# A delta-rule scan of 256 steps, written out instead of looped on the engines

**Profiler page.** The page is one execution under the profiler, slowest core; times in us unless marked ns, Lnnn a source line. Parts: engine busy times, 40 slices in busy tenths (PEclk is TensorE's granted clock), DMA queues, the critical chain, the costliest instruction groups (busy, mean ns, idle before and its releaser), DMA issues. The chain is left out here.

```text
span 6015.7 us, 173669 instructions
## 1 busy us (share of the span) xinstructions
PE 4693.8 (78%) x67664; PEld 2987.3 (50%) x67664; DVE 4249.3 (71%) x6571; ACT 4238.6 (70%) x8543; POOL 2640.4 (44%) x1155
## 2 busy tenths in 40 slices
PE   1000089999999999987676689999999999969888
PEld 0000056666666666652222356666666666635454
DVE  6777777777777777756565567777777777756666
ACT  4444267777777777746888767777777777748778
POOL 0000065656555556622444466555656666501330
PEclk6555599999999999986666699999999999989999
DMA  1000022222222222210000022222222222200000
GB/s 52 0 0 0 14 67 58 65 63 64 55 68 56 71 56 68 59 37 1 1 0 0 12 56 66 62 65 60 65 60 62 66 63 65 55 22 2 4 3 8
DMA packets 181342, 248.33 MB, mean 41 GB/s; under 512 B 52077, under 2 KB 80233, under 8 KB 180073
## 3 DMA queue, kind: packets, MB, share of 16 engines
q1 hardware_dynamic: 176264, 221.95, 14.8%
q10 hardware_dynamic: 4320, 15.73, 0.9%
HBM read 43.50 MB, written 5.24 MB: 8 GB/s over the span
## 5 line engine op out<-in xcount | busy, mean ns | idle before, releaser
L402 PE MATMUL PS<-arena 128*128 128x512 f32 x2304 | 1197.6, 617 | 28.7 <-ACT arena L766 18.6
L1089 POOL TENSOR_TENSOR lns<-arena 128x1024 f32<-128x1024 f32 x192 | 544.7, 2837 | 1006.1 <-DVE arena L975 711.5
L1089 POOL TENSOR_TENSOR arena<-arena 128x1024 f32<-128x1024 f32 x192 | 549.1, 2860 | 461.8 <-DVE arena L975 461.8
L964 DVE TENSOR_REDUCE arena<-arena 128x32 f32<-128x2048 f32 x192 | 439.0, 2287 | 424.4 <-ACT arena L766 424.4
L461 PEld LDWEIGHTS PS<-arena 64*64 64x64 f32 x24576 | 494.0, 136 | 199.6 <-issue 198.8
L1486 PE MATMUL PS<-arena 128*128 128x512 f32 x8 | 5.4, 838 | 701.2 <-DVE arena L1415 701.2
L1092 POOL TENSOR_TENSOR arena<-arena 128x1024 f32<-128x1024 f32 x192 | 548.2, 2855 | 0.0
L1092 POOL TENSOR_TENSOR lnc<-arena 128x1024 f32<-128x1024 f32 x192 | 547.4, 2851 | 0.0
L461 PE MATMUL PS<-arena 64*64 64x32 f32 x24576 | 524.0, 223 | 10.5 <-issue 9.6
L2489 POOL TENSOR_TENSOR arena<-arena 128x1024 f32<-128x1024 f32 x128 | 297.0, 2359 | 467.9 <-ACT arena L2320 467.9
L402 PEld LDWEIGHTS PS<-arena 128*128 128x128 f32 x2304 | 376.6, 192 | 250.1 <-issue 110.7
(11 more groups left out here) (277 smaller groups left out, 10761.0 us busy)
## 6 DMA issues: line engine op xcount, KB each, us to landing
arena<-arena SPq DMA_DIRECT2D x2880, 64.0 KB, 2.0
arena<-in_L_ffn_Wqkv ACTq DMA_DIRECT2D x30, 512.0 KB, 4.1
arena<-in_L_ffn_Wo SPq DMA_DIRECT2D x48, 128.0 KB
scratch<-arena SPq DMA_DIRECT2D x4, 1024.0 KB, 4.8
arena<-scratch SPq DMA_DIRECT2D x4, 1024.0 KB, 8.0
arena<-in_L_ffn_W SPq DMA_DIRECT2D x12, 341.0 KB, 3.0
arena<-in_L_ffn_Wqkv SPq DMA_DIRECT2D x6, 512.0 KB, 5.0
arena<-in_ffn_scales SPq DMA_DIRECT2D x12, 128.0 KB, 2.9
```

The lines of the kernel that those rows point to most:

```text
L402: pe.matmul(PS[:, QKV + bank, :], xs[uu % 2][:, par * P:(par + 1) * P], w, start=True, stop=True).then_inc(qkv_ready, 1)
L964: dve.tensor_reduce(nrm[:, 3, :], h3(sq), AX_X, ALU.add).then_inc(norm2_own, 1)
L1089: pool.tensor_tensor(halves(heads(t2)), halves(heads(raws[par]))[:, :, ::-1, :], sine, ALU.mult)\
```

**Old kernel.**

| | before |
|---|---|
| time, median of 3 (lowest to highest) | 6019.99 us (6011.07 to 6025.93) |
| profiled execution: span | 6015.7 us |
| VectorE busy, share of the span | 4249.3 us, 71% |
| ScalarE busy, share of the span | 4238.6 us, 70% |
| 150 to 300 us, within the scan: VectorE, ScalarE, TensorE busy | 108.29, 70.06, 0.00 us |
| ScalarE idle ahead of its first instruction of a step (L1460), waiting for L1378, 256 times | 262.9 us |
| instruction queue q8, whole span | 543 packets, 8.90 MB |
| instruction queues, 84 to 684 us | q14 alone: 1 packet, 0.01 MB |

**Reference program.**

```python
B, T, C = (8, 256, 128)
def step(state, rkv):
    r_t, k_t, v_t = rkv
    pred = jnp.einsum('bhij,bhj->bhi', state, k_t)
    err = pred - v_t
    state = dec * state - et * (err[..., :, None] * k_t[..., None, :])
    n = jnp.maximum(jnp.sqrt(jnp.sum(state * state, axis=(-2, -1), keepdims=True)), 1e-08)
    state = state * jnp.where(n > max_norm, max_norm / n, 1.0)
    wkv = jnp.einsum('bhij,bhj->bhi', state, r_t)
    return (state, wkv)
...
x = x + _L0_attn_a_ref(_layernorm(x, axis=-1), ...)   # the scan
x = x + _L0_ffn_ref(...)                              # and seven parts more
```

**Modification.** The two loops are gone: all 256 steps are written out in both engines' programs. Every count that is waited for and every column address becomes a constant. The instructions that compute, their order, their waits and the tiles are the same.

```diff
-        STEPS = 4
...
-            with dve.Fori(0, T // STEPS) as turn:
-                for q in range(STEPS):
-                    g = turn * STEPS + q
-                    n = turn * STEPS * 8 + 8 * q + 8
-                    m = turn * STEPS * 4 + 4 * q + 4
-                    col = ds(g, 1)
...
-                    before = a0_H[:, ds(g * 64, 64)]
-                    after = a0_H[:, ds(g * 64 + 64, 64)]
+            for g in range(T):
+                n = 8 * g + 8
+                m = 4 * g + 4
+                col = slice(g, g + 1)
...
+                before = a0_H[:, g * 64:(g + 1) * 64]
+                after = a0_H[:, (g + 1) * 64:(g + 2) * 64]
...
-            with act.Fori(0, T // STEPS) as turn:
-                for q in range(STEPS):
-                    g = turn * STEPS + q
-                    m = turn * STEPS * 4 + 4 * q + 4
-                    act.wait_ge(scan_step, turn * STEPS * 8 + 8 * q + 14)
...
-                    act.activation(a0_F[:, ds(g + 1, 1)], a0_small[:, 2:3], ACT.Exp, scale=-0.5).then_inc(scan_norm, 1)
...
-                    act.activation(a0_DF[:, ds(g + 1, 1)], a0_F[:, ds(g + 1, 1)], ACT.Identity, scale=a0_head[:, 2:3])\
-                       .then_inc(scan_norm, 1)
+            for g in range(T):
+                m = 4 * g + 4
+                act.wait_ge(scan_step, 8 * g + 14)
...
+                act.activation(a0_F[:, g + 1:g + 2], a0_small[:, 2:3], ACT.Exp, scale=-0.5).then_inc(scan_norm, 1)
...
+                act.activation(a0_DF[:, g + 1:g + 2], a0_F[:, g + 1:g + 2], ACT.Identity, scale=a0_head[:, 2:3])\
+                   .then_inc(scan_norm, 1)
```

More of the change, by code:

```diff
@@ L1350, in a0_vector @@
             dve.wait_ge(s_unit, 15)
-            with dve.Fori(0, T // STEPS) as turn:
-                for q in range(STEPS):
-                    g = turn * STEPS + q
-                    n = turn * STEPS * 8 + 8 * q + 8
-                    m = turn * STEPS * 4 + 4 * q + 4
-                    col = ds(g, 1)
-                    kj = r3(a0_K)[:, :, col].rearrange("p j o -> p o j").broadcast_to([P, HD8, HD8])
-                    ke = r3(a0_KEs)[:, :, col].rearrange("p j o -> p o j").broadcast_to([P, HD8, HD8])
-                    before = a0_H[:, ds(g * 64, 64)]
-                    after = a0_H[:, ds(g * 64 + 64, 64)]
[L1362 to L1386, removed]
@@ new lines, in a0_vector @@
+            for g in range(T):
+                n = 8 * g + 8
+                m = 4 * g + 4
+                col = slice(g, g + 1)
+                kj = r3(a0_K)[:, :, col].rearrange("p j o -> p o j").broadcast_to([P, HD8, HD8])
+                ke = r3(a0_KEs)[:, :, col].rearrange("p j o -> p o j").broadcast_to([P, HD8, HD8])
+                before = a0_H[:, g * 64:(g + 1) * 64]
+                after = a0_H[:, (g + 1) * 64:(g + 2) * 64]
+                dve.wait_ge(scan_step, n - 1)
+                dve.tensor_tensor(prod, before.rearrange("p (i j) -> p i j", j=HD8), kj, ALU.mult)\
+                   .then_inc(scan_step, 1)
+                dve.wait_ge(scan_step, n + 1)
+                dve.tensor_reduce(pred, prod, AX_X, ALU.add).then_inc(scan_step, 1)
+                dve.wait_ge(scan_norm, m - 1)
+                dve.wait_ge(scan_step, n + 2)
+                dve.scalar_tensor_tensor(err, pred, a0_F[:, col], r3(a0_V)[:, :, col].rearrange("p i o -> p (i o)"),
+                                         ALU.mult, ALU.subtract).then_inc(scan_step, 1)
+                dve.wait_ge(scan_step, n + 3)
+                dve.scalar_tensor_tensor(grow9[:, 0:8], err, a0_alpha[:, col],
+                                         r3(a0_bv)[:, :, col].rearrange("p i o -> p (i o)"),
+                                         ALU.mult, ALU.add).then_inc(scan_step, 1)
+                dve.tensor_tensor(outer, err.rearrange("p (i o) -> p i o", o=1).broadcast_to([P, HD8, HD8]),
+                                  ke, ALU.mult).then_inc(scan_step, 1)
+                dve.wait_ge(scan_step, n + 4)
+                dve.scalar_tensor_tensor(a0_step[:, 160:169], err9, 1.0, grow9, ALU.mult, ALU.mult,
+                                         accum_out=a0_small[:, 0:1]).then_inc(scan_step, 1)
+                dve.wait_ge(scan_norm, m)
+                dve.wait_ge(scan_step, n + 5)
+                dve.scalar_tensor_tensor(after, before, a0_DF[:, col], a0_step[:, 64:128],
+                                         ALU.mult, ALU.add).then_inc(scan_step, 1)
+                dve.wait_ge(scan_step, n + 6)
+                dve.tensor_scalar(grow9[:, 8:9], a0_small[:, 0:1], decay2, decay2, ALU.mult, ALU.min)\
+                   .then_inc(scan_step, 1)
@@ L1454, in a0_scalar @@
             act.wait_ge(s_unit, 15)
-            with act.Fori(0, T // STEPS) as turn:
-                for q in range(STEPS):
-                    g = turn * STEPS + q
-                    m = turn * STEPS * 4 + 4 * q + 4
-                    act.wait_ge(scan_step, turn * STEPS * 8 + 8 * q + 14)
[L1460 to L1463, removed]
-                    act.activation(a0_F[:, ds(g + 1, 1)], a0_small[:, 2:3], ACT.Exp, scale=-0.5).then_inc(scan_norm, 1)
-                    act.wait_ge(scan_norm, m + 3)
-                    act.activation(a0_DF[:, ds(g + 1, 1)], a0_F[:, ds(g + 1, 1)], ACT.Identity, scale=a0_head[:, 2:3])\
-                       .then_inc(scan_norm, 1)
+            for g in range(T):
+                m = 4 * g + 4
+                act.wait_ge(scan_step, 8 * g + 14)
+                act.activation(a0_small[:, 1:2], a0_small[:, 0:1], ACT.Relu, bias=eps[:, 4:5]).then_inc(scan_norm, 1)
+                act.wait_ge(scan_norm, m + 1)
+                act.activation(a0_small[:, 2:3], a0_small[:, 1:2], ACT.Ln, bias=eps[:, 5:6]).then_inc(scan_norm, 1)
+                act.wait_ge(scan_norm, m + 2)
+                act.activation(a0_F[:, g + 1:g + 2], a0_small[:, 2:3], ACT.Exp, scale=-0.5).then_inc(scan_norm, 1)
+                act.wait_ge(scan_norm, m + 3)
+                act.activation(a0_DF[:, g + 1:g + 2], a0_F[:, g + 1:g + 2], ACT.Identity, scale=a0_head[:, 2:3])\
+                   .then_inc(scan_norm, 1)
             act.wait_ge(s_stat, 9)
```

**Effect.** The kernel now needs 2.3% less time.

| | before | after |
|---|---|---|
| time, median of 4 (lowest to highest) | 6018.06 us (6011.07 to 6025.93) | 5880.93 us (5865.68 to 5894.11) |
| profiled execution: span | 6015.7 us | 5863.9 us |
| first to last start of a step's first instruction | 85.51 to 680.42: 594.9 us | 83.02 to 538.42: 455.4 us |
| step without a disturbance, from start to start | 2.28 to 2.29 us | 1.77 to 1.79 us |

The ratio is 0.9769, 95% interval 0.9755 to 0.9783: 137.1 us of the medians. The scan alone became 139.5 us shorter in the profiled executions; the rest of their difference of 151.8 us lies outside it (the profiled execution of after is also its fastest).

A forecast was written before the change was run, and what follows sets the result against it. The prediction took the scan to be bound by VectorE's chain of small waiting instructions. Register work 125 us, turns 12 us and up to some 50 us of gaps gave 137 to 188 us; taking 158 us, it forecast 5862 us (5822 to 5907).

The forecast's parts named there:

- VectorE's chain bounds the scan, and that what a step loses the program loses: Scan: 255 intervals of small dependent VectorE instructions take 594.8 us, 2.33 us a step, with no other engine working beside it.
- the register work, 0.49 us a step, is all on the path: Five VectorE lines of the scan: removing their register work by its own length gives 256 x 0.49 = 125 us.
- the turns cost 64 x 0.19 us: Turn of the scan's loop: every fourth L1363 starts about 0.19 us later; removing this gives 12 us more.
- the gaps shrink beyond their register work, by up to 51 us: Four places in a VectorE step: gaps shrinking to L1366's 0.03 us give about 0.05 us more each, some 50 us.
- ScalarE's path becomes about as long as VectorE's: ScalarE from L1378 to the next L1369: about as long as VectorE's path afterwards, so not the whole upper end was taken.
- fetching could bring the opposite outcome (40 stops of 4.5 us): Written-out programs fetched during the scan: some 40 stops of 4.5 us lose 180 us, time about 6040 us; slower 0.04.

The follow-up runs named there:

- the loop of a single turn: Kernel before with all 256 steps written out in one turn; counts and addresses, addresses alone, or counts alone from its register: 5881.23, 5882.34, 5879.15 us.

**Why the prediction was right in direction and range, and wrong in some of its terms.**

A step on VectorE is, in order and by before's lines: a first product (L1363), its reduction (L1366), the error (L1369), a growth term (L1372), an outer product (L1375), a sum of squares (L1378), the update of the state (L1382) and a growth factor (L1385).

**The main cause.** The change is worth what VectorE no longer does between a wait and the instruction behind it: working out a column's address from a register. With only the addresses made constant, the loop of 64 turns and the counts from the register kept, the kernel took 5886.99 us (ratio to before 0.9772, 0.9749 to 0.9796), and the whole change 5880.93 us (0.9769, 0.9755 to 0.9783). With two turns of 128 steps and the register work kept, it took 6035.3 us (1.0013, 0.9998 to 1.0027). So the address work carries the gain, and neither constant counts nor the end of the turns is needed for it.

That the first two times agree so closely is partly luck. With only the addresses constant, VectorE's own step fell further, to 1.67 us, but three steps in four wait for ScalarE, and every fourth pays for the turn (1.91 us). How much of the gain is ScalarE's own address work was not tried in a kernel. The trace of before speaks against a large share of it: ScalarE's third instruction of a step, for whose factor the next step's error waits, ended 0.22 us (at least 0.21) before the reduction for which the error also waits, and ScalarE waited for VectorE in all 256 steps.

**Why address work costs and count work hardly does.** The growth term, L1372 of before, has both: count work on the line of its wait, L1371 (ALU_OP), and the address work of the earlier trace rows (FUSED_REGOPS). In the trace of before (count, min/median/max ns, first and last start us):

```profile
L1371 DVEq ALU_OP  x256: 40/40/40, 86.3 to 681.1; - x128
```

The same two lines with the addresses alone made constant, in a trace that has no FUSED_REGOPS on them:

```profile
L1373 DVEq ALU_OP  x256: 40/40/40, 86.6 to 540.7; - x128
...
L1374 DVE SCALAR_TENSOR_TENSOR arena<-arena x256: 231/231/232, 86.8 to 540.9; 128x8 f32<-128x8 f32 x128
```

The count is worked out while the instruction before is still at work: in before's step at 302.56 us the 40 ns of L1371 start at 303.28 us, and L1369 is busy from 303.26 to 303.49; in all 256 steps they start 0.02 us after the start of L1369. The address work does not run there. It starts 0.04 us after the end of L1369 (at 303.53), takes 0.09, and L1372 itself starts 0.05 us after that (at 303.67): 0.18 us of idle time in every one of the 256 steps. In the records of this trace the wait for `scan_step` is marked on the address work of L1372, 256 times, and never on its computing instruction. With constant addresses it is marked on the computing instruction, L1374, 256 times, and that starts 0.04 us after the end of the one before; so it does in the trace of after (301.68 against 301.41 + 0.23). So the address work stood behind the wait, and the computing instruction behind both.

Two pieces of VectorE's count work in a step do stand behind a wait, one between the two waits of the error and one between those of the update. The first shows its cost in the kernel with constant addresses, in the steps that ScalarE holds: its 40 ns (L1370) start 0.04 us after the end of the ScalarE instruction that is waited for, and the error starts 0.045 us after them, 0.12 us after that end (medians).

**That VectorE's chain bounds the scan, and that what a step loses the program loses.** Right: 139.5 us in the scan, 137.1 between the medians. ScalarE does work beside it (70.06 us of busy time between 150 and 300 us in before), but off the path.

**That the register work, 0.49 us a step, is all on the path.** Right in the sum alone, and that by luck. A step without a turn fell by 0.51 us, from 2.288 to 1.779 (medians). But the 65 ns ahead of the outer product gave nothing: that instruction, the only one of the step's eight on VectorE that waits for no count, starts 0.15 us after its forerunner in both traces. Its address work had no wait to stand behind and ran beside the instruction ahead: in the step of the earlier trace rows from 303.69 to 303.76 us, while L1372 was busy from 303.67 to 303.90. The gap ahead of the growth term gave 0.14 us for its 93 ns, and the gap ahead of the error 0.08 us for as many. What the outer product and the error fell short, the other gaps gave over their length.

**That the turns cost 64 x 0.19 us.** The size is that of the trace before: 63 steps of 2.47 to 2.51 us instead of 2.29, 11.5 us in all. With two turns of 128 steps and the registers kept, though, late steps took it back: 47 of them, 11.4 us, and 4.0 us more in the one step with the jump. The changed kernel, which brought 31 packets of instructions in its scan where that one brought 72, kept nearly all of the turns' 11 us: 11 of its steps take 1.80 us or more, and all its late steps together cost 1.8 us.

**That the gaps shrink beyond their register work, by up to 51 us, of which the forecast of 158 us took 21.** This step missed, and it is the term that was too large: the scan gave 139.5 us, 130 of steps (255 x 0.51) and 10 of turns less late steps, so beyond the 0.49 us of register work there was only 0.02 us a step, 5 us. The upper end, 137 + 51 = 188 us, is 48 us too much. Late steps account for 2 us of that. The rest, by medians over the steps, is 0.18 us a step: 0.065 at the outer product, 0.067 at the error, 0.029 at the update of the state, 0.033 at the next product, less 0.013 elsewhere.

The error and the update are the only two instructions that wait for two semaphores. In the changed kernel they start 0.10 us after the end of what they wait for, instead of about 0.04, since one of the two waits stands in an instruction of its own (EVENT_SEMAPHORE, 21 ns, 256 times on L1365 and on L1378 of after). It starts 0.04 us after the end of what it waits for, and the computing instruction follows 0.045 us after it. The error still started 0.10 us after the reduction when its factor was ready a step earlier (a kernel with an older norm factor: step 1.78 us), and came at 0.03 us, the update at 0.04 us, with constant addresses and counts from the register, where that instruction is absent and the trace marks the wait for ScalarE on a piece of count work ahead (40 ns, on L1370 and L1383). So these waits cost about 0.06 us twice in a step, 31 us in the scan. Three traces show it, but no kernel changed that alone.

**That ScalarE's path becomes about as long as VectorE's, and so takes away part of the upper end.** The length is about right, but it is not why the upper end was missed. In the changed kernel ScalarE's third instruction ends at 301.28 us and the error starts at 301.41; with the older factor, which frees the error of ScalarE, the step stayed at 1.78 us. From the start of an error to the end of the ScalarE instruction that the next one needs, the trace of after has 1.65 us; with 0.04 us until the next error starts, an estimate of the step that ScalarE alone would allow is 1.69 us. It would have stopped a larger gain there, and with constant addresses and counts from the register it did stop one, at 1.77 us (there the count work behind the wait adds 0.08). So the caution that kept the forecast below 188 us was right in its direction by luck: its reason did not apply.

**That fetching could bring the opposite outcome (40 stops of 4.5 us).** The transfers came, 31 packets between 84 and 560 us where there had been one, but the late steps cost 1.8 us together and none more than 0.36. No run shows a stop of 4.5 us: that figure and the 40 were assumptions of mine, worked out from no row. The longest idle time of VectorE within a scan, in any trace, was the 3.78 us at the jump of the kernel with two turns.

**What to carry to other kernels.**

In a chain of small dependent instructions, look for register work on the lines that wait: here an address from a register put its 0.09 us of work, and 0.05 us more until the instruction started, behind the wait, while the 40 ns of a count were mostly worked out ahead of it. Constants for the addresses were enough (5886.99 us against 5880.93 for the whole change); turns and counts may stay, if the addresses can be had without the register. Look for instructions with two waits too: here, with constant counts, one of the two became an instruction of its own and cost about 0.06 us each time. Before adding up what a chain would save, draw the other engine's chain: shortening one stops paying where it meets the other, here at 1.77 us a step where only the addresses were constant.

**What the runs showed of the hardware that was not expected.**

The one jump back in the loop of 128 steps was far dearer than those in the loop of four: 3.78 us of idle time ahead of the first instruction of the turn, against 0.26 us, where the same instruction within a turn has 0.08. An instruction with two waits, one of them in an instruction of its own, started about 0.10 us after the end of what it waited for; one with a single wait, where nothing else was at work on the engine, 0.03 to 0.04 us after. And the loop of a single turn left no register work in the trace of the scan at all: 168553 instructions ran, four more than in the changed kernel with 168549.
